# A counting sort of graph edges: four bf16 pieces per edge in place of six, and granules of sixteen records in place of eight

### What is the reference?

```python
# 12500 nodes, 256 features, 200000 edges (src, dst, edge_weight)
xn = _layernorm(x)
deg = segment_sum(ew_sl, row_sl)                # row = src, with self-loops
dinv = where(deg > 0, rsqrt(deg), 0)
norm = dinv[row_sl] * ew_sl * dinv[col_sl]
h7 = segment_sum((xn @ W)[col_sl] * norm[:, None], row_sl) + b
x = x + MLP(h7) + linear_attention(xn)
x = x + moe_ffn(_layernorm(x))                  # 8 experts, top 2
```

### What does the change do?

Each edge is stored in four bf16 pieces: low half of `dst` with bit 14 set, kept as a bf16 bit pattern; row in its block and the seven low bits of the weight, again as a bit pattern; and the rest of the weight as two bf16 values that are added. The first two land in the two halves of the record's first word by a copy, the other two are added into its second word. The next stage puts the weight's low bits back by a shift and an OR. A granule holds 16 records instead of 8, so a lot takes 4 scatters instead of 5, and a lane has 64 slots instead of 40. The diff, cut to its changed lines:

```diff
-GRANULE_BITS = 3
+GRANULE_BITS = 4
...
-PIECES = 6
-SAME = 8192.0
+PIECES = 4
+ROW_AT = 16
+ROUND_BITS = 7
+assert DST_BITS <= 14 and BLOCKS < P - 1 and P == 128
+SAME = 16384.0
...
-        rest, rest2 = src.bitcast(F32), block_i.bitcast(F32)
+        short_ew, rest = tmp_i.bitcast(F32), block_i.bitcast(F32)
+        ew_bits = ew.bitcast(I32)
...
-                for v, of in enumerate((tmp_i, block_i, tmp_i, ew, rest, rest2)):
-                    if v == 3:
-                        act.wait_ge(ew_in, 16)
-                    else:
-                        act.wait_ge(piece_done, v + 1 if v < 3 else v)
-                    act.activation(s.pieces[:, v, :], of, ACT.Copy).then_inc(piece_cast, 1)
+                low_half = lambda words: words.bitcast(BF16).rearrange("p (n two) -> p n two", two=2)[:, :, 0]
+                act.wait_ge(piece_done, 1)
+                act.activation(s.pieces[:, 0, :], low_half(tmp_i), ACT.Copy).then_inc(piece_cast, 1)
+                act.wait_ge(piece_done, 4)
+                act.activation(s.pieces[:, 1, :], low_half(src), ACT.Copy).then_inc(piece_cast, 1)
+                act.wait_ge(piece_done, 5)
+                act.activation(s.pieces[:, 2, :], short_ew, ACT.Copy).then_inc(piece_cast, 1)
+                act.wait_ge(piece_done, 6)
+                act.activation(s.pieces[:, 3, :], rest, ACT.Copy).then_inc(piece_cast, 1)
...
-                dve.tensor_scalar(tmp_i, src, P - 1, 14, ALU.bitwise_and, ALU.logical_shift_left).then_inc(piece_done, 1)
...
-                dve.tensor_scalar(block_i, dst, (P - 1) << 7, None, ALU.bitwise_and).then_inc(piece_done, 1)
+                dve.tensor_scalar(tmp_i, dst, 1 << DST_BITS, None, ALU.bitwise_or).then_inc(piece_done, 1)
...
-                dve.wait_ge(piece_cast, 1)
-                dve.tensor_scalar(tmp_i, dst, P - 1, None, ALU.bitwise_and).then_inc(piece_done, 1)
+                dve.wait_ge(ew_in, 16)
+                dve.tensor_scalar(block_i, ew_bits, (1 << ROUND_BITS) - 1, 64, ALU.bitwise_and, ALU.bitwise_xor).then_inc(piece_done, 1)
+                dve.wait_ge(piece_done, 1)
+                dve.tensor_scalar(dst, src, P - 1, 64 << 7, ALU.bitwise_and, ALU.bitwise_or).then_inc(piece_done, 1)
...
+                dve.wait_ge(piece_done, 3)
+                dve.scalar_tensor_tensor(out=src, in0=block_i, scalar=float(P), in1=dst, op0=ALU.mult,
+                                         op1=ALU.add).then_inc(piece_done, 1)
...
-                dve.wait_ge(piece_cast, 4)
-                dve.tensor_tensor(rest, ew, s.pieces[:, 3, :], ALU.subtract).then_inc(piece_done, 1)
+                dve.wait_ge(piece_cast, 1)
+                dve.tensor_scalar(tmp_i, ew_bits, -(1 << ROUND_BITS), None, ALU.bitwise_and).then_inc(piece_done, 1)
...
-                dve.wait_ge(piece_cast, 5)
-                dve.tensor_tensor(rest2, rest, s.pieces[:, 4, :], ALU.subtract).then_inc(piece_done, 1)
+                dve.wait_ge(piece_cast, 3)
+                dve.tensor_tensor(rest, short_ew, s.pieces[:, 2, :], ALU.subtract).then_inc(piece_done, 1)
...
-                    pool.wait_ge(rec_done, n + 1 + ONE)
+                    pool.wait_ge(rec_done, 2 * (n + 1) + TWO)
...
-                dve.sem_inc(rec_done, ONE)
+                dve.sem_inc(rec_done, TWO)
...
                     dve.wait_ge(out_done, n + 1)
-                    dve.tensor_reduce(rec[:, h, :, :], OUT.rearrange("p (w j) s -> p s w j", w=2), AX.X,
+                    dve.tensor_copy(rec[:, h, :, :].bitcast(BF16)[:, :, 0:2],
+                                    OUT[:, 0:2, :].rearrange("p j s -> p s j")).then_inc(rec_done, 1)
+                    dve.tensor_reduce(rec[:, h, :, 1], OUT[:, 2:, :].rearrange("p j s -> p s j"), AX.X,
                                       ALU.add).then_inc(rec_done, 1)
...
-                    pe.wait_ge(rec_done, n + ONE)
+                    pe.wait_ge(rec_done, 2 * n + TWO)
...
+        low_bits_done, whole = k.sem("rows_low_bits_done"), k.sem("rows_whole")
...
-                    act.activation(to if w == 0 else to.bitcast(F32), ps_T[n % 2][:, 0:P * len(span(g))],
+                    act.activation(to.bitcast(F32), ps_T[n % 2][:, 0:P * len(span(g))],
...
                                       ALU.add).then_inc(joined, 1)
+                    words = by_tile[0][:, part, :].bitcast(I32).rearrange("p g (l w) -> p g l w", w=2)
+                    low_bits = by_tile[1][:, part, 0:P].bitcast(I32)
+                    dve.wait_ge(joined, n + 1)
+                    dve.tensor_scalar(low_bits, words[:, :, :, 0], ROW_AT + 7, (1 << ROUND_BITS) - 1, ALU.logical_shift_right,
+                                      ALU.bitwise_and).then_inc(low_bits_done, 1)
+                    dve.wait_ge(low_bits_done, n + 1)
+                    dve.tensor_tensor(words[:, :, :, 1], words[:, :, :, 1], low_bits, ALU.bitwise_or).then_inc(whole, 1)
                 dve.wait_ge(tiles_begun, STEP_TILES)
...
-                        dve.tensor_scalar(high_i[:, part], k.recs[:, part, 0], DST_BITS + 5, None,
-                                          ALU.logical_shift_right).then_inc(loc_done, 1)
-                        dve.tensor_scalar(low_i[:, part], k.recs[:, part, 0], DST_BITS, LOW - 1, ALU.logical_shift_right,
+                        dve.tensor_scalar(high_i[:, part], k.recs[:, part, 0], ROW_AT + 5, HIGH - 1, ALU.logical_shift_right,
+                                          ALU.bitwise_and).then_inc(loc_done, 1)
+                        dve.tensor_scalar(low_i[:, part], k.recs[:, part, 0], ROW_AT, LOW - 1, ALU.logical_shift_right,
...
-                        dve.tensor_tensor(k.recs[:, 0:TILES, 0], k.recs[:, 0:TILES, 0], high_i, ALU.max).then_inc(spread_done, 1)
+                        dve.tensor_tensor(k.recs[:, 0:TILES, 0], k.recs[:, 0:TILES, 0], high_i, ALU.bitwise_or).then_inc(spread_done, 1)
...
-                    pe.wait_ge(joined, g // 4 + 1)
+                    pe.wait_ge(joined if w == 0 else whole, g // 4 + 1)
...
-                    dve.tensor_scalar(loc_i[:, h, :], now[:, :, 0], DST_BITS, None,
-                                      ALU.logical_shift_right).then_inc(loci_done, 1)
+                    dve.tensor_scalar(loc_i[:, h, :], now[:, :, 0], ROW_AT, P - 1, ALU.logical_shift_right,
+                                      ALU.bitwise_and).then_inc(loci_done, 1)
```

### What did one profiled run look like?

How to read it: one execution, slowest core, us unless ns; L and a number is a source line. 1 busy time by engine, 2 the same in 40 slices (tenths; PEclk the granted TensorE clock), 3 DMA queues, 4 the chain that set the end, 5 groups by cost and what they waited for, 6 DMA issues and landing times. The chain is left out here.

```text
span 4311.3 us, 76666 instructions
## 1 busy us (share of the span) xinstructions
PE 3248.2 (75%) x20540; PEld 2555.1 (59%) x20541; DVE 2759.8 (64%) x7400; ACT 1576.1 (37%) x4972; POOL 2668.8 (62%) x2429
## 2 busy tenths in 40 slices
PE   5788875757776766677557777777777589999995
PEld 4556654734444444444346666666666479999985
DVE  7999997846555655565545555555555665555577
ACT  2777773411111111111003333333333255555552
POOL 1888886256666666666666666666666236666663
PEclk8888887578888888888778888898888789999998
DMA  4322223543333333333334444444444412222367
GB/s 158 48 26 28 26 28 52 175 123 111 110 107 109 112 110 106 112 110 111 100 92 131 130 126 132 127 128 132 128 130 126 154 41 71 70 70 71 120 222 268
DMA packets 292327, 466.67 MB, mean 108 GB/s; under 512 B 96008, under 2 KB 197901, under 8 KB 292240
## 3 DMA queue, kind: packets, MB, share of 16 engines
q0 software_dynamic: 139776, 272.98, 23.9%
q1 hardware_dynamic: 140127, 183.95, 12.8%
q10 hardware_dynamic: 12338, 8.71, 0.6%
HBM read 361.91 MB, written 104.56 MB: 108 GB/s over the span
## 5 line engine op out<-in xcount | busy, mean ns | idle before, releaser
L1712 POOL DMA_INDIRECT rows<-table,idx x1664 | 1588.0, 954 | 909.1 <-issue 508.8
L2014 DVE TENSOR_TENSOR acc<-acc,ps_seg 128x256 f32 x1664 | 694.9, 418 | 937.1 <-remote 774.4
L2179 PE MATMUL ps_seg<-rows,pick 128*128 128x256 f32 x3328 | 1007.2, 432 | 370.6 <-DVE acc L2014 282.4
L2179 PEld LDWEIGHTS ps_seg<-rows,pick 128*128 128x128 f32 x3328 | 664.5, 214 | 551.6 <-issue 460.9
L860 POOL DMA_INDIRECT records<-sort_rec,sort_addr x280 | 530.1, 1893 | 180.7 <-issue 91.3
L1856 DVE TENSOR_SCALAR pick<-iota_row,loc,ewt 128x128 f32<-128x128 f32 x1680 | 526.5, 362 | 23.5 <-remote 15.2
L2632 POOL DMA_INDIRECT y_rows<-arena,spot x204 | 294.5, 1444 | 209.1 <-DVE arena L2681 60.6
L2774 PE MATMUL ps_h<-arena,up_now 128*128 128x128 f32 x3264 | 401.6, 276 | 4.7 <-issue 2.5
L2774 PEld LDWEIGHTS ps_h<-arena,up_now 128*128 128x128 f32 x3264 | 382.7, 193 | 8.2 <-issue 8.0
L2758 PE MATMUL ps_y<-down_now,arena 128*128 128x256 f32 x1632 | 385.9, 379 | 0.0
L1058 PE MATMUL ps_out<-acc 128*128 128x240 bf16 x1568 | 265.6, 349 | 120.9 <-DVE acc L979 120.8
(11 more groups left out here) (403 smaller groups left out, 4928.1 us busy)
## 6 DMA issues: line engine op xcount, KB each, us to landing
rows<-table,idx POOLq DMA_INDIRECT x1664
acc<-y_rows SPq DMA_DIRECT2D x20, 896.0 KB
x_early<-in_x SPq DMA_DIRECT2D x118, 128.0 KB
xn<-in_x SPq DMA_DIRECT2D x100, 128.0 KB
xT_dram<-xT SPq DMA_DIRECT2D x98, 128.0 KB
xn<-xT_dram SPq DMA_DIRECT2D x49, 256.0 KB
skip<-in_x SPq DMA_DIRECT2D x98, 128.0 KB
x_rows<-acc SPq DMA_DIRECT2D x49, 256.0 KB
```

Source lines behind the costliest of these rows:

```text
L1712: pool.indirect_dma_start(out=rows[:, t, :], out_offset=None, in_=k.table, in_offset=bass.IndirectOffsetOnAxis(idx[:, h, t:t + 1], 0)).the ...
L2014: dve.tensor_tensor(here, here, sums(u), ALU.add).then_inc(added[u], 1)
L2179: last = pe.matmul(sums(t), pick[:, h, t, :], rows[:, t, :], start=True, stop=True)
```

### How long did it take before?

| | us |
|---|---|
| median of 3 runs | 4319.1 (4310.6 to 4319.77) |
| profiled execution | 4313.01 |
| its span | 4311.3 |
| PE busy | 3248.2 (75%) |
| DVE (VectorE) busy | 2759.8 (64%) |
| ACT (ScalarE) busy | 1576.1 (37%) |
| POOL (GpSimd) busy | 2668.8 (62%) |
| scatters of the sort (line 860), 280 of them | 530.1 busy, from 105.4 to 725.2 |

### What was predicted before the run?

The prediction took VectorE in the sort as the bound: 38 us for lots, 1 for setup and 3 for the degree stage, less 2 for the tail, add 40 us, giving 4359 us, between 4344 and 4371, with chance 0.90 slower.

### Faster or slower?

New time over old: 1.0092, so slower.

The changed kernel takes 4357.21 us (median of 6 runs, 4350.92 to 4360.78); the kernel before took 4318.31 us (6 runs beside it). The ratio is 1.0092, with a 95% interval of 1.0079 to 1.0105: 0.92% slower, 38.9 us. The two profiled spans, 4311.3 and 4351.3 us, differ by 40.0 us.

What follows compares the result with a forecast made beforehand.

Steps and rivals of the forecast that it cites:

- VectorE sets the pace: In the sort, VectorE is busy 145.50 of every 150 us and is the limit; TensorE and ScalarE about 120.
- The sizes of the single instructions: VectorE per lot: slot one-hot plus 0.35 us, each weighted copy 1906 to 2021 ns, copy and reduction 285 ns each.
- The term of the lots, 38 us: In the sort, VectorE's work grows by 0.68 us in each of 56 lots, 38 us.
- a scatter less shortens no lot: In the sort, VectorE does not wait for GpSimd's scatters, so taking one of five away shortens only the tail.
- The tail, -2 us: After the last lot, one scatter of 1.55 us and a gap of 0.3 us fall away, about 2 us with the queue.
- Setup, 1 us: Setup gains one net integer pass on VectorE, taken as 1 us.
- the degree stage, 3 us: Each joined group gets a shift and an OR over 512 words, 0.6 us each, 3 us in all.
- No change in the gathers: The gather stages, which wait for the sort, should not change.
- The four terms: Lots 38 us, setup 1, degree stage 3 and tail -2, summed to 40 us.
- The rival in the prediction: Scatter contention in the sort: a lot would fall by 1.0 us, kernel near 4263 us; chance of faster 0.06.

### Why was the prediction right, and where it was off?

**VectorE sets the pace: right.** The prediction read 145.50 of 150 us busy on VectorE in the sort as the limit and took GpSimd, nearly as full, for a follower, so that one scatter of five less would shorten no lot (a lot is the 28 x 128 edges that pass through the sort at a time). With one of its five scatters left out, the kernel before all but kept its lot: 11.12 us against 11.16. With one of the four left out, the changed kernel kept its own: 11.77 against 11.76 us.

**The main cause.** A lot grew from 11.16 to 11.76 us because VectorE makes and weights 64 slots in place of 40. Its slot one-hot takes 1082 ns in place of 733, and its two weighted products 2021 ns each in place of 1906: the pieces fell from 6 to 4, but 4 x 64 is more than 6 x 40. With VectorE's work narrowed to 40 slots, and everything else of the change kept, the kernel took 4275.98 us and a lot 10.24 us. Over the whole sort the lots account for 32.8 of the 40.0 us between the two profiled spans.

**The sizes of the single instructions: right.** The product was forecast at 2021 ns (by the lane one-hot of the same size) and took 2021; the one-hot at 1084 and took 1082; the copy and the reduction of 128 elements at 285 each and took 283 and 279.

**The term of the lots, 38 us, was too large.** The prediction summed 0.68 us of growth in each of 56 lots. From the first lot's lane one-hot to the last lot's record the sort grew by 32.8 us, 0.59 per lot, and a steady lot by 0.60. From the start of one VectorE instruction to the start of the next, in the mean of 40 lots, the one-hot of slots gave 0.35 and the two products 0.23, as forecast. The copy and the reduction gave 0.07 where 0.1 had been taken. And 0.045 came back that the sum did not have: in the kernel before, the fifth scatter begins inside a short integer instruction, and the next one starts 0.251 us after it; with four scatters it starts after 0.206. With the fifth scatter alone left out of the kernel before, a lot fell by the same 0.04 us. So the step "a scatter less shortens no lot" missed by that much.

**The tail, -2 us, was too hopeful.** The prediction expected the stretch after the last lot to lose one scatter with its gap. GpSimd did end sooner after the last record, with one scatter less. But the next stage began 9.5 us after the last scatter's own end where it had been 7.5 us. The changed kernel's rows, start and duration, and below them the stretch between, first in the kernel before, then in the changed one (last but one value: the share of the DMA engines that was busy):

```profile
755.86 1.55 POOL L871 DMA_INDIRECT records<-sort_rec,sort_addr  x1 [0.30 <-issue]
...
766.89 0.09 DVE L1339 MEMSET recs<- 128x32 int32 x1 [17.40 <-PEq L140]
...
728.00:734.00 6.00, 0.00 (x0) 0.00 (x0) 0.00 (x0) 0.00 (x0) 0.00 (x0) 0.50 0.00 0
...
758.50:766.50 8.00, 0.00 (x0) 0.00 (x0) 0.00 (x0) 0.00 (x0) 0.00 (x0) 0.50 0.00 0
```

In the kernel before, the last record was begun at 715.78, the last scatter at 725.21 and the next stage at 734.24; in the changed kernel the record was begun at 749.01. From the last record to the next stage the gain was 0.6 us. The data are not what takes longer: the last DMA packets of the scatters end 1.0 us after the last scatter in both kernels (727.7 and 758.4 us), and then nothing moves. Nor is it the wider granule. The wait was 9.5 us in every kernel with four scatters to a lot: the kernel before with its fifth left out, and four pieces with eight-record granules and the fifth left out, among them. With five scatters and four pieces it was 7.6 us, and in the changed kernel with only three, 7.4. What happens in those 2 us stays open.

**Setup, 1 us: too large; the degree stage, 3 us: near.** The first lane one-hot of the sort begins 0.4 us later; the 1.0 us by which the first record is later holds the first lot's own growth too. The degree stage measured 3.7 us up to its first one-hot. The shift and the OR took 0.43 and 0.69 us, 0.6 each having been forecast.

**No change in the gathers: open.** They took 2495.4 us in the kernel before and 2499.1 in the other kernel with its gather code; in the changed kernel and the four others with its code they took 2499.8 to 2504.6 us. Two profiles against five do not tell a small loss from the spread. The sum came to 40 us in the prediction, and the timed runs differ by 38.9. The four terms that it was added up from measured 32.8 + 0.4 + 3.7 - 0.6 = 36.3 us between the two profiles; the rest of the 40.0 us between them is the gathers' +6.6 and two gains of 1.4 and 1.5 us before and after them, none of which was forecast. So it is luck that the total is nearer than its terms.

**What the change would have had to win.** The rival in the prediction was contention: scatters of 1.55 us take 1.9 on average, and VectorE's rows might hide a like loss. (It called 1.553 us the best; that is the median, and the shortest took 1.548.) They hide none in the long products: the lane one-hot takes 2.02 us in the first lot, ahead of any scatter, and 2.02 us on average later. The loss is on the other side. And it explains why four pieces and wide granules come as a pair. With four pieces alone, granules of eight and five scatters, the kernel took 4363.58 us and a lot 12.01 us: VectorE had less work, GpSimd became the limit, and its scatters were held up more than before (2071 ns on average against 1893). VectorE waited there until a lot's scatters had landed and then began its longest product just before the second scatter of the next lot, which took about 3.0 us or more in 48 of the 56 lots. With four pieces and only four scatters of eight-record granules (the fifth and its records left out) a lot took 9.96 us and the kernel 4254.01 us. Four scatters in place of five are thus worth 2.05 us per lot, but only in a kernel whose VectorE has less to do; the 64 slots by which the change buys it cost 1.8 us of VectorE's work per lot against 40 (9.96 to 11.76), and the six-piece kernel stood at 11.16.

### What carries over to other kernels?

Multiply out what a change trades before believing its name: fewer pieces times more slots was 256 in place of 240 columns, and the one-hot ahead of them grew by 60%. An engine that is nearly as full as the leader can cost next to nothing until the leader is relieved, here 0.04 us per lot; then it not only leads, it can be worse than its own busy time promised, as in the kernel with four pieces and granules of eight: a lot of 12.0 us, where at most 10.7 had been worked out from the scatters of the kernel before. A way to see it cheaply is to leave one unit of its work out, in the kernel with the leader relieved and in the one without: 2.05 us against 0.04 us per lot.

### What did the runs show of the hardware?

A scatter issued by GpSimd takes 1.55 us undisturbed. One that begins inside a bf16 `TENSOR_TENSOR` of VectorE takes longer by nearly what is left of that instruction. The lot of the changed kernel, start and duration, shows four scatters:

```profile
399.42 2.02 DVE L978 TENSOR_TENSOR acc<-acc,sort_lane 128x3584 bf16<-128x3584 bf16 x1
...
400.31 2.55 POOL L871 DMA_INDIRECT records<-sort_rec,sort_addr  x1 [2.22 <-DVE sort_rec L1008]
...
402.57 3.96 DVE L990 TENSOR_TENSOR acc<-sort_in_slot,sort_piece 128x3584 bf16<-128x3584 bf16 x2
403.16 2.85 POOL L871 DMA_INDIRECT records<-sort_rec,sort_addr  x1 [0.30 <-issue]
...
406.32 1.63 POOL L871 DMA_INDIRECT records<-sort_rec,sort_addr  x1 [0.30 <-issue]
...
408.25 1.55 POOL L871 DMA_INDIRECT records<-sort_rec,sort_addr  x1 [0.30 <-issue]
```

The first begins 1.13 us before the lane one-hot's end and takes 1.00 us more; the second begins 1.43 us before the end of the first product (2.02 us from 402.57) and takes 1.30 us more; the third begins 0.21 us before the end of the second product and takes 0.08 us more; the fourth begins beside a reduction from PSUM and takes 1.55. With four pieces and five scatters, one that begins 1.79 us before the end takes 1.66 us more (3.21 us). In all of them the stretch is the rest of VectorE's instruction less about 0.13 us, and in each of the seven traces that is the median for the scatters that begin inside such products. The product itself is not lengthened; a short integer instruction beside which a scatter began took 0.22 us in place of 0.17.

The Trainium skill, "SBUF — State Buffer", section "Who interferes with whom", states that a VectorE instruction with two SBUF inputs contends with a GpSimd instruction that reads SBUF. On GpSimd's side the traces agree, with 1.55 us grown to 3.21. The same section takes it from an earlier test, partly by inference, that `tensor_tensor` does not stall the descriptors that GpSimd writes; these indirect scatters, which take their addresses from SBUF, are held up all the same, be it in reading the addresses or in writing descriptors, which the traces do not tell apart. It also states that the order of issue decides which of the two is blocked. Where the scatter began first, VectorE was not blocked: in the kernel before, the one-hot of blocks began 0.08 us after a scatter (400.91 after 400.83 us) and took 1.57 us, its median being 1.575.
